# Layer 1 attention: compact q and k projections, with the stacks filled by transfers on the chip

### What does this kernel compute?

```python
y = x @ map_w[subject].T + map_b[subject]        # per batch, 512 x 256
q, k, v = y @ Wq + bq, y @ Wk + bk, y @ Wv + bv  # 16 heads of 16
s = q @ k.T / 4, masked to keys <= query
x = x + softmax(s) @ v @ Wo + bo
```

### What was edited?

The weights of q and k are no longer repeated: `project` makes all of q and k of a batch in four groups of six matmuls, before `values`. ScalarE writes the high parts with the bias added, and VectorE the low parts. The stacks, four in turn, are filled from these by transfers inside SBUF: seven for a pair on the sync queue (three copies of 32 rows for q, the zero rows for the shift, three copies of 16 rows for the pair's first k) and three of 16 rows on ScalarE's queue for its second k. The constant rows of k are loaded once. The scores by row use four PSUM banks in turn in place of two. The projection of batch b + 1 stands between two batches, in front of the weight sums; the last group's copy by ScalarE goes behind the next batch's map.

```diff
-SHIFT_ROW, SHIFT = 3 * HD, 64.0
+SHIFT_ROW, SHIFT = 6 * HD, 64.0
 SLOTS = 6
+STACKS = 4
...
+        sp.dma_start(stage, t["wqk"]).then_inc(w_in, 16)
+        sp.wait_ge(cleared, 4)
+        sp.wait_ge(const_in, ALL_CONSTS)
+        for a in range(2):
+            row = SHIFT_ROW + a
+            sp.dma_start(k_st[row:row + 1, :, a, :], t["shift_row"]).then_inc(shift_rows, 16)
+        sp.wait_ge(shift_rows, 32)
...
+        def stack(b, p):
+            if p >= STACKS:
+                sp.wait_ge(pe_s, b * H + 2 * (p - STACKS) + 2)
+            elif type(b) is not int:
+                sp.wait_ge(pe_s, b * H + 2 * (p - STACKS) + 2)
+            slot, arrived = p % STACKS, stack_in[p % STACKS]
+            rows, chunk = slice((p % 4) * 2 * HD, (p % 4 + 1) * 2 * HD), p // 4
+            for n, part in enumerate((qk_hi, qk_hi, qk_lo)):
+                sp.dma_start(q_st[2 * HD * n:2 * HD * (n + 1), slot, :], part[rows, 0, chunk, :]).then_inc(arrived, 16)
+            sp.dma_start(q_st[SHIFT_ROW:SHIFT_ROW + 2, slot, :], no_shift[:, :]).then_inc(arrived, 16)
+            for n, part in enumerate((qk_lo, qk_hi, qk_hi)):
+                at = 2 * HD * n
+                sp.dma_start(k_st[at:at + HD, slot, 0, :], part[rows.start:rows.start + HD, 1, chunk, :]).then_inc(arrived, 16)
+        def stacks(b):
+            sp.wait_ge(qk_lo_done, (b + 1) * 2 * DC)
+            for p in range(PAIRS):
+                stack(b, p)
+        stacks(0)
         with sp.Fori(1, B) as b:
             sp.wait_ge(y_done, b * DC)
             load_map(b)
+            stacks(b)
...
-        def project(b, p, n, done):
-            at = slice(p * P, p * P + P)
-            if p >= 1:
-                pe.wait_ge(qk_done, b * 3 * PAIRS + 3 * (p - 1) + 2 * n + 1)
-            for k in range(DC):
-                pe.matmul(ps[:, n, :], wqk_hi[:, n, k, at], y_hi[:, k, :], start=(k == 0), stop=False)
-                pe.matmul(ps[:, n, :], wqk_hi[:, n, k, at], y_lo[:, k, :], start=False, stop=False)
-                pe.matmul(ps[:, n, :], wqk_lo[:, n, k, at], y_hi[:, k, :], start=False, stop=False)
-            pe.matmul(ps[:, n, :], bqk_st[:, n, at], ones2[:, :], start=False, stop=True).then_inc(done, 1)
+        def project(b):
+            pe.wait_ge(y_lo_done, b + 1)
+            for i in range(2):
+                for m in range(DC):
+                    o = ps[:, (2 * i + m + 2) % 4, :]
+                    at = slice(m * P, m * P + P)
+                    for k in range(DC):
+                        pe.matmul(o, wqk_hi[:, i, k, at], y_hi[:, k, :], start=(k == 0), stop=False)
+                        pe.matmul(o, wqk_hi[:, i, k, at], y_lo[:, k, :], start=False, stop=False)
+                        mm = pe.matmul(o, wqk_lo[:, i, k, at], y_hi[:, k, :], start=False, stop=(k == DC - 1))
+                    mm.then_inc(pe_qk, 1)
...
-                pe.wait_ge(qk_done, b * 3 * PAIRS + 3 * p + 3)
+                pe.wait_ge(stack_in[p % STACKS], (b * (PAIRS // STACKS) + p // STACKS + 1) * 16 * STACK_DMAS)
+                pe.wait_ge(second_in[p % STACKS], (b * (PAIRS // STACKS) + p // STACKS + 1) * 16 * SECOND_DMAS)
+                if p == 0:
+                    pe.wait_ge(qk_lo_done, (b + 1) * 2 * DC)
             for qt in range(2 * half, 2 * half + 2):
                 tile = 2 * NT * p + NT * a + qt
                 n = qt * P + P
-                if tile >= 2:
-                    pe.wait_ge(row_max, b * 2 * NT * PAIRS + tile - 1)
-                o = ps[:, 2 + tile % 2, :]
-                pe.matmul(o[:, 0:n], q_st[:, p % 3, qt * P:qt * P + P], k_st[:, p % 3, a, 0:n], start=True, stop=False)
+                if tile >= 4:
+                    pe.wait_ge(row_max, b * 2 * NT * PAIRS + tile - 3)
+                o = ps[:, tile % 4, :]
+                pe.matmul(o[:, 0:n], q_st[:, p % STACKS, qt * P:qt * P + P], k_st[:, p % STACKS, a, 0:n], start=True, stop=False)
                 pe.matmul(o[:, n - P:n], identb[:, :], later_key[:, :], start=False, stop=True).then_inc(pe_row, 1)
...
-            for p in range(2):
-                project(b, p, 0, pe_q)
-                project(b, p, 1, pe_k)
             for a in range(2):
                 row_scores(b, 0, a, 0)
                 row_scores(b, 0, a, 1)
             for p in range(PAIRS):
-                ahead, stacks = p + 1 < PAIRS, p + 2 < PAIRS
+                ahead = p + 1 < PAIRS
                 shift(b, p)
                 if ahead:
                     row_scores(b, p + 1, 0, 0)
                 scores(b, 2 * p)
                 if ahead:
                     row_scores(b, p + 1, 0, 1)
-                if stacks:
-                    project(b, p + 2, 0, pe_q)
                 if p >= 2 and p % 2 == 0:
                     weigh(b, p // 2 - 1, p)
                 if ahead:
                     row_scores(b, p + 1, 1, 0)
                 if ahead:
                     row_scores(b, p + 1, 1, 1)
-                if stacks:
-                    project(b, p + 2, 1, pe_k)
                 scores(b, 2 * p + 1)
...
-        pe.wait_ge(w_done, 2 + 2 * DC)
         with pe.Fori(0, B - 1) as b:
             heads(b)
             linear_map(b + 1)
             weigh(b, NG - 1, PAIRS - 1)
+            project(b + 1)
             weight_sums(b)
             values(b + 1)
...
-        def high_parts(b, p):
-            act.wait_ge(pe_q, b * PAIRS + p + 1)
-            act.activation(q_hi[:, :], ps[:, 0, :], ACT.Copy).then_inc(qk_hi, 1)
-            act.wait_ge(pe_k, b * PAIRS + p + 1)
-            act.activation(k_hi[:, :], ps[:, 1, :], ACT.Copy).then_inc(qk_hi, 1)
+        act.wait_ge(w_in, 16)
+        act.activation(flat_hi, stage, ACT.Copy).then_inc(whi_done, 1)
+        def high_parts(b):
+            if type(b) is not int:
+                for arrived in stack_in:
+                    act.wait_ge(arrived, b * (PAIRS // STACKS) * 16 * STACK_DMAS)
+                for arrived in second_in:
+                    act.wait_ge(arrived, b * (PAIRS // STACKS) * 16 * SECOND_DMAS)
+            for n in range(2 * DC):
+                i, m = n // DC, n % DC
+                act.wait_ge(pe_qk, b * 2 * DC + n + 1)
+                act.activation(qk_hi[:, i, m, :], ps[:, (n + 2) % 4, :], ACT.Identity, bias=bqk[:, i, m:m + 1]).then_inc(qk_hi_done, 1)
         def weights(b, h):
             act.wait_ge(pe_s, b * H + h + 1)
...
             act.wait_ge(pe_av, b * NG + g + 1)
             act.activation(att[:, g, :], ps[:, 7, :], ACT.Copy).then_inc(att_done, 1)
+        def second_keys(b, p):
+            if p >= STACKS:
+                act.wait_ge(pe_s, b * H + 2 * (p - STACKS) + 2)
+            start, chunk = (p % 4) * 2 * HD + HD, p // 4
+            for n, part in enumerate((qk_lo, qk_hi, qk_hi)):
+                at = 2 * HD * n + HD
+                act.dma_start(k_st[at:at + HD, p % STACKS, 1, :], part[start:start + HD, 1, chunk, :]).then_inc(second_in[p % STACKS], 16)
         def heads(b):
-            high_parts(b, 0)
-            high_parts(b, 1)
+            act.wait_ge(qk_lo_done, (b + 1) * 2 * DC)
+            for p in range(STACKS):
+                second_keys(b, p)
             for p in range(PAIRS):
                 weights(b, 2 * p)
                 if p >= 2 and p % 2 == 0:
                     keep_group(b, p // 2 - 1)
-                if p + 2 < PAIRS:
-                    high_parts(b, p + 2)
                 weights(b, 2 * p + 1)
-            keep_group(b, NG - 1)
+                if p + STACKS < PAIRS:
+                    second_keys(b, p + STACKS)
+        high_parts(0)
         with act.Fori(0, B - 1) as b:
             heads(b)
             map_out(b + 1)
+            keep_group(b, NG - 1)
+            high_parts(b + 1)
         heads(B - 1)
+        keep_group(B - 1, NG - 1)
...
-        def split_stacks(b, p):
-            dve.wait_ge(qk_hi, b * 2 * PAIRS + 2 * p + 1)
-            if p >= 3:
-                dve.wait_ge(pe_s, b * H + 2 * (p - 3) + 2)
-            dve.scalar_tensor_tensor(q_st[:, p % 3, :], q_hi[:, :], signs[:, 0:1], ps[:, 0, :], ALU.mult, ALU.add).then_inc(qk_done, 1)
-            dve.wait_ge(qk_hi, b * 2 * PAIRS + 2 * p + 2)
-            for a in range(2):
-                r = slice(A * a, A * a + A)
-                dve.scalar_tensor_tensor(k_st[r, p % 3, a, :], k_hi[r, :], signs[r, 1:2], ps[r, 1, :], ALU.mult, ALU.add).then_inc(qk_done, 1)
+        def low_parts(b):
+            if type(b) is not int:
+                for arrived in stack_in:
+                    dve.wait_ge(arrived, b * (PAIRS // STACKS) * 16 * STACK_DMAS)
+                for arrived in second_in:
+                    dve.wait_ge(arrived, b * (PAIRS // STACKS) * 16 * SECOND_DMAS)
+            for n in range(2 * DC):
+                i, m = n // DC, n % DC
+                dve.wait_ge(qk_hi_done, b * 2 * DC + n + 1)
+                dve.scalar_tensor_tensor(qk_lo[:, i, m, :], ps[:, (n + 2) % 4, :], bqk[:, i, m:m + 1], qk_hi[:, i, m, :],
```

(90 more changed lines are left out.)

1 line of the change is left out of this document (removed).

### What does the profiler show before the change?

How to read it: one execution, slowest core, us unless ns; L and a number is a source line. 1 busy time by engine, 2 the same in 40 slices (tenths; PEclk the granted TensorE clock), 3 DMA queues, 4 the chain that set the end, 5 groups by cost and what they waited for, 6 DMA issues and landing times. The chain is left out here.

```text
span 1852.1 us, 23754 instructions
## 1 busy us (share of the span) xinstructions
PE 1551.1 (84%) x8148; PEld 752.4 (41%) x8148; DVE 1087.6 (59%) x1714; ACT 814.7 (44%) x1164; POOL 530.9 (29%) x530
## 2 busy tenths in 40 slices
PE   5988879878678999955888788887888997998988
PEld 1424334343234566632433434333334443444443
DVE  4756647565376899986655646455344346345354
ACT  2824527246158978842332313224122352333453
POOL 0402505206057322205899940000123003003000
PEclk8998989888789999976999989999799998998989
DMA  7990020000045211133100000000110001010000
GB/s 250 281 28 3 20 82 14 9 0 24 0 144 167 83 50 50 44 100 130 58 18 11 6 6 0 0 0 1 64 46 1 1 1 57 0 54 4 1 12 12
DMA packets 70696, 84.74 MB, mean 46 GB/s; under 512 B 27408, under 2 KB 55768, under 8 KB 69080
## 3 DMA queue, kind: packets, MB, share of 16 engines
q1 hardware_dynamic: 65290, 68.10, 14.0%
q0 software_dynamic: 5328, 15.62, 2.4%
HBM read 54.51 MB, written 29.18 MB: 45 GB/s over the span
## 5 line engine op out<-in xcount | busy, mean ns | idle before, releaser
L1923 DVE TENSOR_REDUCE l_mx<-ps 128x1 f32<-128x128 f32 (+3 forms) x256 | 113.9, 485 | 78.5 <-PE ps L1722 78.3
L1399 DVE TENSOR_SCALAR_CACHE_REDUCE below<-mag_w,trial 128x2048 bf16<-128x2048 f32 x62 | 145.3, 2344 | 1.6 <-DVE trial L1391 0.2
L2472 DVE SCALAR_TENSOR_TENSOR c_h_lo<-ps,c_h_hi 128x512 f16<-128x512 f32 x96 | 65.4, 688 | 127.0 <-ACT c_h_hi L2370 127.0
L1322 ACT ACTIVATE rows<-mag_w,trial 128x2048 bf16<-128x2048 f32 x62 | 124.3, 2006 | 33.1 <-DVE trial L1391 31.5
L2370 ACT ACTIVATE c_h_hi<-ps 128x512 f16<-128x512 f32 x96 | 57.0, 596 | 178.8 <-PE ps L2207 178.7
L2205 PE MATMUL ps<-c_h_hi,net_hi 128*128 128x512 f16 x256 | 102.2, 399 | 32.9 <-DVE c_h_lo L2472 28.6
L1858 ACT ACTIVATE l_prob<-ps 128x1280 f32<-128x1280 f32 x64 | 79.2, 1237 | 108.6 <-PE ps L1744 108.6
L877 POOL TENSOR_TENSOR prob<-prob,causal 128x256 f32<-128x256 f32 x64 | 52.1, 815 | 225.7 <-DVE prob L721 224.2
L1721 PE MATMUL ps<-l_k_st,l_q_st 128*128 128x128 f16 (+3 forms) x256 | 71.8, 319 | 50.7 <-DVE l_k_st L1917 32.3
L2630 POOL TENSOR_TENSOR type_hi<-type_stage,zero 128x4096 f16<-128x4096 f32 x4 | 28.1, 7012 | 297.2 <-DMA type_stage<-in_type_wo 244.7
L2206 PE MATMUL ps<-c_h_lo,net_hi 128*128 128x512 f16 x256 | 101.9, 398 | 0.0
(11 more groups left out here) (438 smaller groups left out, 4213.7 us busy)
## 6 DMA issues: line engine op xcount, KB each, us to landing
slots<-rows SPq DMA_DIRECT2D x1, 17280.0 KB, 69.0
w_first<-in_experts SPq DMA_DIRECT2D x48, 256.0 KB, 3.7
x_row<-slots SPq DMA_DIRECT2D x39, 128.5 KB, 2.0
w_hi<-routed_out SPq DMA_DIRECT2D x8, 512.0 KB, 8.4
type_stage<-in_type_wi SPq DMA_DIRECT2D x4, 1024.0 KB, 4.8
type_stage<-in_type_wo SPq DMA_DIRECT2D x4, 1024.0 KB, 6.8
prob<-in_l_up SPq DMA_DIRECT2D x1, 2304.0 KB, 9.2
mag_w<-in_f_w SPq DMA_DIRECT2D x2, 1024.0 KB
```

The lines of the kernel that those rows point to most:

```text
L1322: act.activation(marks, mag[2][:, :], ACT.Sign, bias=trial[:, 2 + i:3 + i].bitcast(F32), scale=-1.0, accum_out=count[:, 2 + i:3 + i]).then ...
L1399: dve.tensor_scalar(below[:, :], values[:, :], limit, 0.0, ALU.is_lt, ALU.add, accum_out=into).then_inc(counted, 1)
L1923: dve.tensor_reduce(mx[:, p % 2, qt, a:a + 1], ps[:, 2 + tile % 2, 0:qt * P + P], AX, ALU.max).then_inc(row_max, 1)
L2472: dve.scalar_tensor_tensor(h_lo[:, q % 4, :], ps[:, q % 4, :], 0.0, h_hi[:, q % 4, :], ALU.max, ALU.subtract).then_inc(h_lo_done, 1)
```

### How long did it take before?

| | |
|---|---|
| median of three runs | 1858.0 us (1848.12 to 1858.47) |
| the profiled execution | 1854.0 us, its span 1852.1 us |
| busy over the span | PE 1551.1, DVE 1087.6, ACT 814.7, POOL 530.9 us |
| the stretch 883 to 1298 us | PE 336.4, DVE 235.3, ACT 132.3, POOL 189.1 us busy of 415; granted clock 0.94 |
| transfers in that stretch | 3% of the 16 DMA engines, 11 GB/s |

### What did the forecast say?

TensorE, VectorE and their hand-offs were taken to set the pace. 64 us less in the heads plus 12 in the gaps made 76 less; some 8 taken off for a lower clock gave 1790 us, between 1762 and 1835.

### What happened to the run time?

Run time went down by 5.5%.

The changed kernel takes 1752.18 us (median of four runs, 1747.23 to 1761.56) against 1856.32 us for the kernel before (four runs as well, one more than above, 1848.12 to 1858.47); the ratio is 0.9453, with a 95% interval of 0.9403 to 0.9502. The profiled execution's span is 1749.9 us against 1852.1, which is 102.2 us less.

A forecast was written before the change was run, and what follows sets the result against it.

The forecast's parts named there:

- I expect 6.5 to 7 us a pair, so 16 us less a batch, 64 us in all.: Within the heads: a pair falls from 8.7 us to 6.5 to 7, 16 us less a batch, 64 us in all.
- Not all 18 us come back, since TensorE's work hid part of VectorE's.: Within the heads: the removed projection matmuls take 18 us a batch, but only part of that is saved.
- The matmuls' time: Projections in the heads: seven matmuls take about 1.5 us, with fourteen removed for each of six pairs.
- The gaps, 4 us each and 12 in all.: Between batches: first projections and splits go, about 9 us, 24 matmuls come in, 5 us; 12 us less in three gaps.
- Some 8 us for a lower TensorE clock when it waits more.: Whole kernel: some 8 us taken off the 76 us saving for a lower TensorE clock with more waiting.
- The transfers are off the path, at 0.46 us an issue.: Stack transfers on the sync queue: seven a pair need 3.2 us against 6.5, so they are off the path.
- The rival to slower: Stack transfers land one after another, 12 us a pair; four batches lose about 100 us: 1960 us; slower had 0.09.

### Why was the prediction right in its direction and wrong in its size?

The kernel got faster, as forecast, but the forecast was 1790 us, in a range of 1762 to 1835, and 1752.2 us lie below it. The main cause of the outcome is the work taken out of the loop over the pairs of heads, TensorE's fourteen matmuls and VectorE's three splitting operations together, with ScalarE's two copies between them: the heads' stretches (first to last exponential of a batch) sum to 189.5 us in place of 276.7. With all of this work put back into the changed kernel, and the scores by row on two banks again, they sum to 272.9 us; with the two banks alone they sum to 200.4, so the work is 72.5 of the 87.2 us.

- *"I expect 6.5 to 7 us a pair, so 16 us less a batch, 64 us in all."* This is the step that failed: what a pair of heads takes once the projections and the splitting are gone, and what that makes for a batch. The mechanism was right, its size was not: the four batches give 87.2 us, or 21.8 each. Two things were mis-sized, about 10 and 13 us of the 23 by estimate.
  The first is the count. The stretch of 69.5 us was divided by eight pairs, 8.7 us each, but from the first to the last exponential there are fifteen steps of a head, seven and a half pairs. A pair took 9.2 us on average before and 6.3 after. With 6.75 us a pair, the middle of the forecast, this count would have given 74 us.
  The second is the pair. The eight maxima were put at 3.9 us, eight times a mean duration of 485 ns, but they overlap: the same row has VectorE busy with them for 113.9 us over 32 pairs, 3.6 each, and after the change they take 3.4 (0.61 and 2.75 in the timeline). The maxima and the addition (0.69) left 1.9 to 2.4 us for the round trip and other waits, and VectorE waited 1.35 us (0.56 and 0.79). A plain pair, one without a weighted sum, takes 5.46 us. One with a weighted sum takes 7.25, and for these, three of eight, the sum had no term, which made the miss smaller.
- *"Not all 18 us come back, since TensorE's work hid part of VectorE's."* The two did overlap, since 2.81 us came back for 5.25 us of work in a plain pair, but the conclusion was wrong: 18.1 us a batch came back for them (200.4 in place of 272.9 us in four batches, on two banks). VectorE's splitting (2.25 us a pair) kept it from adding the turned maxima, and TensorE's key projection kept it from turning the next ones. On two banks a plain pair takes 8.77 us with both, 7.82 with TensorE's work alone and 5.96 with neither; with VectorE's work alone one at the full clock took 7.64 us (6.17 with neither in the same place). So leaving out VectorE's share, with ScalarE's copies, brings 0.95 us while TensorE's stays, and leaving out both brings 2.81.
- *Four banks for the scores by row* had no term in the sum. They brought 10.9 us of the 87.2: on two banks, with nothing else different from the changed kernel, the heads took 200.4 us. The 3.8 us that remain of the 87.2 were not taken apart.
- *The matmuls' time*, 1.5 us for seven, was right: 3.0 us a pair. The Trainium skill's page "TensorE: Matmul & The Clock Gate", section "Back-to-back issue gap", gives 512 / 2.4 + 2.5 ns, about 216 ns, for an isolated one at the full clock and about 131 ns for one in a sustained stream. The trace agrees with the first and not with the second: seven in a row stood 217 ns apart at a granted clock of 1.00 (six steps in 1.30 us), and the measurement decides.
- *The gaps, 4 us each and 12 in all.* They gave 6.0 in the two traces compared. A gain there is no chance: the gaps sum to 133.6 and 140.2 us in two traces of the kernel before, and to 126.7 to 129.9 us in the six traces that have the new code there, the changed kernel's and the five variants'. Its size depends on the clock. At a granted clock of 0.89 the third gap takes 44.2 and 44.0 us with the old code and 41.5 to 41.7 with the new (three variants), so 2.5 us less and not 4. In the changed kernel the clock was 0.93 there and the gap 4.7 us shorter (44.2 to 39.5); in the first two gaps it was 0.84 and 0.85 against 0.88 before, and 0.2 us was lost and 1.6 gained. Of the 9 us that were to go, the 28 matmuls are 6.1 us against 5.2 for the 24 that came; the rest stood for splits and waits, which no run took apart.
- *"Some 8 us for a lower TensorE clock when it waits more."* No row stood behind the 8 us. In the heads the clock hardly fell: 0.92, 0.95, 0.98 and 0.99 in the four stretches against 0.97, 0.96, 0.97 and 0.98. It was lower in two of the gaps, as just said, where it is part of the 6 us missing, and it did fall in the heads of the kernel with VectorE's splitting put back, at 0.77 and 0.78.
- *The transfers are off the path, at 0.46 us an issue.* Off the path, yes: with all ten of a pair on the sync queue the kernel takes 1752.6 us. But the price of an issue was taken from a transfer out of HBM. These, from one part of SBUF to another, mostly take 0.5 to 0.7 us each, so seven take 4.2 to 4.8 us and not 3.2. The sync queue in the changed kernel, as it fills the stacks of the third batch, one pair's seven and the next pair's first two:

```profile
1041.27 1.38 SPq L1684 DMA_DIRECT2D l_q_st<-qk_hi  x2
1042.69 0.60 SPq L1684 DMA_DIRECT2D l_q_st<-qk_lo  x1
1043.33 0.65 SPq L1685 DMA_DIRECT2D l_q_st<-no_shift  x1
1044.03 0.52 SPq L1688 DMA_DIRECT2D l_k_st<-qk_lo  x1
1044.59 1.32 SPq L1688 DMA_DIRECT2D l_k_st<-qk_hi  x2
1046.04 1.16 SPq L1684 DMA_DIRECT2D l_q_st<-qk_hi  x2
```

  They hide because the fill begins 26 to 29 us before the first exponential that needs it, in the second to the fourth batch. The Trainium skill's page "DMA: Bandwidth & Descriptors", section "Rules for kernel authors", has the rule to issue early and to wait late; the trace agrees, for only the first stack of the first batch, with no tail of another batch to hide behind, was waited for (6.8 us).
- *The rival to slower*, transfers landing one after another at 1.2 us or more: landing takes 1.9 us in the median on ScalarE's queue, but they overlap, since the next is issued after 0.5 to 0.7 us, and but for that first one TensorE waited for no stack.
- *The network stage behind the attention*, whose code is the same, took 7.1 us less, and the forecast had no term for it. Ten microseconds at the same place in it (90 us behind its start), first before, then after:

```profile
1415.00:1425.00 10.00, 6.55 (x19) 2.54 (x18) 7.44 (x4) 0.60 (x1) 6.38 (x1) 0.67 0.00 0
```

```profile
1320.00:1330.00 10.00, 8.03 (x35) 3.47 (x34) 7.42 (x10) 1.58 (x5) 3.83 (x1) 0.87 0.00 0
```

  The granted clock was 0.67 before and 0.87 after. It is hardly chance: 526.9 and 527.0 us in two traces of the kernel before, 519.7 to 520.2 in the changed kernel and in those with two banks, with TensorE's work put back and with one queue, 524.0 with VectorE's splitting put back and 528.6 with all of it. At that place the clock is 0.67 in both traces of the kernel before and in the two kernels with VectorE's splitting put back, and 0.85 to 0.88 in the other four. What sets it stays open; no run separated it.

Of the 34 us or so between forecast and result (102 less in the trace against 68 forecast), 23 are the heads, 8 the term for the clock and 7 the network stage, with 6 the other way from the gaps and 2 from the ends, which were taken as even (the first batch's start was, within 1.2 us).

### What carries over to other kernels?

Where two engines hand one value back and forth, look at what each does between receiving it and answering. Work of both that lies there hides in part behind the other's, so taking away one engine's share may bring far less than half of what taking away both does: of 72.5 us here, 20.6 came from leaving out VectorE's and ScalarE's share alone and 15.1 from leaving out TensorE's and ScalarE's, where a lower clock took part of it. Estimate the loop that remains from its own chain of hand-offs, with the time that an engine is busy and not the sum of durations that overlap, and count how many rounds the stretch holds. Copies inside SBUF could replace recomputation here, where they were started 26 us or more ahead; a shorter lead was tried only in the first batch, where TensorE waited 6.8 us for the first stack.

### What did the runs show of the hardware that was not expected?

- An issue of a transfer of 16 to 32 rows of 1 KB inside SBUF mostly occupies the issuing engine for 0.5 to 0.7 us, on the sync queue and on ScalarE's alike (0.59 and 0.61 us in the median); a load of 512 KB from HBM took 0.46 us on the sync queue.
- Of these kernels, the one in which TensorE waited most had the lowest clock in the heads: with VectorE's splitting put back alone TensorE was busy 47.7 of 68.7 us of heads at a granted clock of 0.77 (second batch), with neither 37.4 of 50.8 us at 0.97 (the same batch), with its own matmuls put back 55.0 of 64.3 us at 0.95 (first batch).
- Code that the change doesn't touch ran 7 us faster behind it (519.8 us against 526.9 and 527.0 in two traces of the kernel before), with another granted clock at the same place.
